# Eight attention heads in one loop body: fixed output weights, transposed features, one tile in eight turned by TensorE

**Trace summary.** How to read it: one execution, slowest core, us unless ns; L and a number is a source line. 1 busy time by engine, 2 the same in 40 slices (tenths; PEclk the granted TensorE clock), 3 DMA queues, 4 the chain that set the end, 5 groups by cost and what they waited for, 6 DMA issues and landing times. The chain is left out here.

```text
span 3429.9 us, 57614 instructions
## 1 busy us (share of the span) xinstructions
PE 2828.0 (82%) x14852; PEld 1472.3 (43%) x14852; DVE 2511.8 (73%) x4206; ACT 2390.2 (70%) x2995; POOL 1979.6 (58%) x1051
## 2 busy tenths in 40 slices
PE   8884666666687599999999999999997886894996
PEld 5562111111144355555555555555554454453553
DVE  1255999999933778888888888888886898325666
ACT  1234888888832688888888888888886675223665
POOL 1004999999910477777777777777775001003655
PEclk9566999999955699999999999999999998895998
DMA  4103777777710399999999999999997000000000
GB/s 147 29 24 92 209 210 206 207 208 209 208 48 13 67 178 183 183 183 184 183 183 183 183 183 183 183 185 183 183 183 142 1 0 26 2 1 16 7 3 25
DMA packets 1141872, 431.27 MB, mean 126 GB/s; under 512 B 1104368, under 2 KB 1105456, under 8 KB 1141040
## 3 DMA queue, kind: packets, MB, share of 16 engines
q1 hardware_dynamic: 1141808, 430.47, 58.6%
HBM read 153.48 MB, written 6.29 MB: 47 GB/s over the span
## 5 line engine op out<-in xcount | busy, mean ns | idle before, releaser
L1203 POOL TENSOR_TENSOR Ln<-Z,Hn 128x1024 f16<-128x1024 f32 x512 | 1093.5, 2136 | 349.6 <-ACT Hn L1363 345.7
L1412 DVE CUSTOM_DVE_ANT_0 Z<-psS,neg 128x1024 f32<-128x1024 f32 x512 | 625.1, 1221 | 170.4 <-PE psS L1248 147.5
L1353 ACT ACTIVATE Z<-Z,nb,TS 128x1024 f32<-128x1024 f32 x512 | 630.6, 1232 | 128.8 <-DVE nb L1422 127.6
L724 POOL TENSOR_TENSOR X<-elu,cc 128x1024 f32<-128x1024 f32 x256 | 611.3, 2417 | 39.2 <-DVE elu L786 17.7
L1363 ACT ACTIVATE Hn<-Z 128x1024 f16<-128x1024 f32 x512 | 541.2, 1057 | 53.3 <-ACT Z L1353 39.3
L1248 PE MATMUL psS<-XT,GT 128*128 (+1 forms) x2048 | 528.5, 381 | 4.3 <-DVE mx L1412 1.5
L1264 PE MATMUL psAtt<-EH,XP 128*128 128x512 f16 x1024 | 391.5, 382 | 62.8 <-DMA EL<-Ln 60.7
L1265 PE MATMUL psAtt<-EL,XP 128*128 128x512 f16 x1024 | 390.8, 382 | 0.0
L807 ACT ACTIVATE elu<-v,aggP 128x1024 f32<-128x1024 f32 x256 | 294.1, 1149 | 89.8 <-DVE v L778 83.2
L741 PE MATMUL psB<-BS,SEL 128*128 (+1 forms) x512 | 162.4, 400 | 235.1 <-DVE v L778 217.5
L778 DVE SCALAR_TENSOR_TENSOR v<-hT,aggP,psB 128x1024 f32<-128x1024 f32 x256 | 325.5, 1271 | 25.2 <-PE psB L741 24.8
(11 more groups left out here) (312 smaller groups left out, 4943.9 us busy)
## 6 DMA issues: line engine op xcount, KB each, us to landing
cc<-coef_rows SPq DMA_DIRECT2D x512, 256.0 KB, 3.9
EH<-Hn SPq DMA_TRANSPOSE x512, 3.3
EL<-Ln SPq DMA_TRANSPOSE x512, 3.3
adjT<-in_adjT SPq DMA_DIRECT2D x1, 4096.0 KB, 20.0
adjn<-in_adj SPq DMA_DIRECT2D x8, 512.0 KB, 3.7
xTi<-in_xT SPq DMA_DIRECT2D x4, 512.0 KB, 8.1
adjT<-adjH SPq DMA_DIRECT2D x1, 2048.0 KB, 9.6
xT_batch<-in_xT SPq DMA_DIRECT2D x8, 256.0 KB, 3.7
```

Source lines behind the costliest of these rows:

```text
L724: pool.tensor_tensor(out=y[:, k, :], in0=el[:, k, :], in1=cc[:, k, :], op=ALU.mult)\
L1203: pool.tensor_tensor(out=Ln[:, r, :], in0=Z[:, r, :], in1=Hn[:, r, :], op=ALU.subtract)\
L1353: act.activation(Z[:, r, :], Z[:, r, :], ACT.Exp, bias=nb[:, r:r + 1], scale=TS[q][:, 0:1], accum_out=rs[q][:, t:t + 1]).then_inc(S["exps" ...
L1412: dve.tensor_tensor_reduce(out=Z[:, r, :], in0=psS[t % 2][:, :], in1=neg[:, t, :], scale=1.0, scalar=LOWEST, op0=ALU.add, op1=ALU.max, acc ...
```

**Timings so far.**

- time, median of 3 runs: 3431.84 us (3430.2 to 3432.55)
- profiled execution, time: 3431.64 us
- profiled execution, span: 3429.9 us
- busy: TensorE, VectorE, ScalarE, GpSimd: 2828.0, 2511.8, 2390.2, 1979.6 us
- mean granted TensorE clock: 0.909 of full speed
- first and last start of the low part on GpSimd: 1168.6 and 2629.1 us

**Computes.**

```python
B, N, D, HEADS = 8, 1024, 64, 8          # hidden width of a head: 128
h = x @ W                                # one W for each head
s = einsum('bnd,bmd->bnm', h, h) * graph
s = where(s == 0.0, NEG_INF, s)
a = softmax(s, axis=2)
head = einsum('bnm,bmd->bnd', a, h) + b
x = leaky_relu(concat(heads), 0.01)      # 8 graphs x 1024 nodes x (8*128)
out = gat_layer(x, graph, W_out, b_out)  # W_out: 1024 x 64
```

**Patch.** The loop over units becomes a loop over graphs with the eight heads unrolled in its body (the first and the last graph stand outside the loop), so each head reads its columns of the table `tab` directly and GpSimd's copies of them are gone. The transposed inputs of all graphs are no longer held in SBUF: they are written to DRAM in the preparation and read back for each graph. The output features are kept transposed in `H2T`, with the linear and the ReLU share on two halves of the partitions, by two products of 64 columns for a half unit instead of eight; a new stage `l1_rows` adds the two halves and turns the result into rows of nodes. ScalarE makes the scaled inverse sums and their high part, GpSimd the low part. GpSimd makes the high part of tiles 0 and 4 of a unit, and TensorE with VectorE turns the high part of tile 7 in place of a DMA.

```diff
         Ms = m.sb("Ms", [P, HEADS, D])
         top = m.sb("top", [P, 4, HEADS])
-        bb = m.sb("bb", [P, HEADS, P])
...
+            @block.sync
+            def _(sp):
+                for b in range(B):
+                    sp.wait_ge(S["xt_dve"] if b % 2 else S["xt_act"], b // 2 + 1)
+                    sp.dma_start(st["xT_rows"][cols(b), :], XTt[:, b, :]).then_inc(stored[b], 16)
+                for b in range(B):
+                    sp.wait_ge(stored[b], 16)
...
                     .then_inc(S["m_lo"], 1)
-                for b in range(B):
+                for b in range(1, B, 2):
                     dve.wait_ge(S["xt_ps"], b + 1)
-                    dve.tensor_copy(st["XT2"][D:P, b, :], psX[b % 2][D:P, :]).then_inc(S["xt_dve"], 1)
...
             def _(act):
                 act.wait_ge(S["m_ps"], 1)
                 act.activation(Ms[:, :, :], psM[:, :, :], ACT.Abs).then_inc(S["m_abs"], 1)
-                for b in range(B):
+                for b in range(0, B, 2):
                     act.wait_ge(S["xt_ps"], b + 1)
-                    act.activation(st["XT1"][D:P, b, :], psX[b % 2][0:D, :], ACT.Copy).then_inc(S["xt_act"], 1)
-                    act.activation(st["XT1"][0:D, b, :], psX[b % 2][0:D, :], ACT.Copy).then_inc(S["xt_act"], 1)
+                    act.activation(XTt[:, b, :], psX[b % 2][:, :], ACT.Copy).then_inc(S["xt_act"], 1)
...
         neg = c["neg"]
-        TS = [m.sb(f"TS{q}", [P, 2]) for q in range(2)]
-        TW = [m.sb(f"TW{q}", [P, TAB]) for q in range(2)]
+        XT1 = [m.sb(f"XT1{k}", [P, N], F16) for k in range(2)]
+        XT2 = [m.sb(f"XT2{k}", [P, N], F16) for k in range(2)]
         GT = [m.sb(f"GT{q}", [P, N], F16) for q in range(2)]
...
+            for k in range(HEADS):
+                unit(0, k)
+            with eng.Fori(1, B - 1) as b:
+                for k in range(HEADS):
+                    unit(b, k)
+            for k in range(HEADS):
+                unit(B - 1, k)
...
+                def stage(b, k):
+                    reach(sp, S["scores"], NT * HEADS * b if k else NT * (HEADS * (b - 1) + 4))
                     apart(sp, c)
-                    sp.dma_start_transpose(EH[half][:, :, cols(r)], Hn[:, r, :]).then_inc(hi_turned[r], 16)
-                    sp.wait_ge(S["lo"], g + 1)
+                    for n, X12 in enumerate((XT1, XT2)):
+                        for rows in (slice(0, D), slice(D, P)):
...
+                        apart(sp, c)
+                    if t not in BY_PE:
+                        wait_high(sp, u, t)
+                        apart(sp, c)
+                        sp.dma_start_transpose(EH[half][:, :, cols(r)], Hn[:, r, :]).then_inc(hi_turned[r], 16)
+                    sp.wait_ge(S["lo"], NT * u + t + 1)
                     apart(sp, c)
                     sp.dma_start_transpose(EL[half][:, :, cols(r)], Ln[:, r, :]).then_inc(lo_turned[r], 16)
...
+                def high(u, t):
+                    pool.wait_ge(S["exps"], NT * u + t + 1)
+                    wait_high_free(pool, u, t)
+                    apart(pool, c)
+                    pool.tensor_copy(Hn[:, t % 4, :], Z[:, t % 4, :]).then_inc(S["hi_pool"], 1)
...
+                def sums_low(i):
+                    pool.wait_ge(S["rinv_sc"], i + 1)
+                    pool.wait_ge(S["rinv_hi"], i + 1)
+                    apart(pool, c)
+                    pool.tensor_tensor(out=r16[:, 1, :], in0=rinv32[:, :], in1=r16[:, 0, :], op=ALU.subtract)\
+                        .then_inc(S["rinv"], 1)
...
+                        if t in BY_POOL and there(u):
+                            high(u, t)
+                        if t == 1 and there(u - 1):
+                            sums_low(2 * u - 1)
+                        if t == 5 and there(u):
+                            sums_low(2 * u)
+                        if there(u):
+                            low(u, t)
...
+                def turn_high(u, t):
+                    n = BY_PE.index(t)
+                    wait_high(pe, u, t)
+                    if n:
+                        pe.wait_ge(S["e_hi"], len(BY_PE) * u + n)
+                    elif there(u + 1):
+                        pe.wait_ge(S["gt"], u + 2)
+                    else:
+                        pe.wait_ge(S["e_hi"], len(BY_PE) * u)
+                    for j in range(NT):
+                        last = pe.transpose(psG16[:, cols(j)], Hn[:, t % 4, cols(j)], c["ident16"][:, :])
+                    last.then_inc(S["e_ps"], 1)
...
+                    reach(pe, S["h2"], i)
+                    pe.matmul(psY[:, :], tab[:, k, 0:HID], OT[:, :], start=True, stop=True).then_inc(S["y_ps"], 1)
+                def times_wout(i, k):
                     pe.wait_ge(S["y"], i + 1)
-                    for t in range(4):
-                        pe.matmul(psY[:, cols(t, D)], OT[:, cols(t)], TW[q][:, WLIN:WLIN + D], start=True, stop=False)
-                        last = pe.matmul(psY[:, cols(t, D)], yr[:, cols(t)], TW[q][:, WOUT:WOUT + D],
-                                         start=False, stop=True)
-                    last.then_inc(S["h2_ps"], 1)
...
+                def sums_high(i):
+                    act.wait_ge(S["inverted"], i + 1)
+                    reach(act, S["r_ps"], i)
+                    act.activation(rinv32[:, :], rinv[:, :], ACT.Copy, scale=SUM_SCALE).then_inc(S["rinv_sc"], 1)
+                    act.activation(r16[:, 0, :], rinv[:, :], ACT.Copy, scale=SUM_SCALE).then_inc(S["rinv_hi"], 1)
...
+                    _, k1 = shifted(b, k, -1)
+                    for t in range(NT):
+                        new = ahead(b, k, t)
                         if new:
                             exps(*new)
-                            high(new[0], new[2], first and t < 2)
-                        if t == 0 and not last:
+                        if t == 3 and there(u):
+                            sums_high(2 * u)
+                        if t == 7 and there(u):
+                            sums_high(2 * u + 1)
+                        if new and new[2] in BY_ACT:
+                            high(HEADS * new[0] + new[1], new[2])
+                        if t == 0 and there(u + 1):
                             g_high(u + 1)
...
+                def evict_high(u, t):
+                    dve.wait_ge(S["e_ps"], len(BY_PE) * u + BY_PE.index(t) + 1)
+                    reach(dve, S["o_ps"], 2 * u)
+                    apart(dve, c)
+                    dve.tensor_copy(EH[1][:, :, cols(t % 4)], psG16.rearrange("p (j n) -> p j n", n=P))\
+                        .then_inc(S["e_hi"], 1)
+                def invert(i, q, half):
                     dve.wait_ge(S["exps"], 4 * i + 4)
-                    if not early:
-                        dve.wait_ge(S["r_ps"], i)
-                    dve.reciprocal(rinv[:, :], rs[q][:, 4 * half:4 * half + 4]).then_inc(S["rinv32"], 1)
-                    dve.wait_ge(S["rinv32"], i + 1)
-                    dve.scalar_tensor_tensor(out=r16[:, 0, :], in0=rinv[:, :], scalar=SUM_SCALE, in1=rinv[:, :],
-                                             op0=ALU.mult, op1=ALU.max).then_inc(S["rinv_hi"], 1)
-                    dve.wait_ge(S["rinv_hi"], i + 1)
-                    dve.scalar_tensor_tensor(out=r16[:, 1, :], in0=rinv[:, :], scalar=SUM_SCALE, in1=r16[:, 0, :],
-                                             op0=ALU.mult, op1=ALU.subtract).then_inc(S["rinv"], 1)
...
+                def add_h2(i, b, k, half):
+                    dst = H2T[:, b, cols(half, HALF)]
                     dve.wait_ge(S["h2_ps"], i + 1)
-                    dve.tensor_tensor(out=dst, in0=dst, in1=psY[:, 0:4 * D].rearrange("p (t f) -> p t f", f=D),
-                                      op=ALU.add).then_inc(S["h2"], 1)
...
+def l1_rows(nc, c, H2T, H2):
...
+            @block.tensor
+            def _(pe):
+                pe.wait_ge(fold, 1)
+                for b in range(B):
+                    if b >= 4:
+                        pe.wait_ge((by_act, by_dve)[b % 2], b // 2 - 1)
+                    for t in range(NT):
+                        last = pe.matmul(ps[b % 4][:, t, :], H2T[:, b, cols(t)], FOLD[:, :], start=True, stop=True)
+                    last.then_inc(turned, 1)
+            @block.vector
+            def _(dve):
+                dve.tensor_tensor(out=FOLD[:, :], in0=c["ident"][:, 0:D], in1=c["ident"][:, D:P], op=ALU.add)\
+                    .then_inc(fold, 1)
+                for b in range(1, B, 2):
+                    dve.wait_ge(turned, b + 1)
+                    dve.tensor_copy(H2[:, :, b, :], ps[b % 4][:, :, :]).then_inc(by_dve, 1)
+            @block.scalar
...
+            st = dict(c, H2T=H2T, XP=mi.sb("XP", [P, NT, B, 2 * D], F16), M12=mi.sb("M12", [P, HEADS, D], F16),
+                      lin=mi.sb("lin", [P, 1]), tab=w["l1"]["tab"],
+                      xT_rows=nc.dram_tensor("xT_rows", [B * P, N], F16).ap())
             l1_prepare(nc, w, c, X, st)
             l1_heads(nc, c, st)
```

(236 more changed lines are left out.)

167 lines of the change are left out of this document (70 added, 97 removed).

**Outcome.** The kernel now needs 1.9% more time.

The changed kernel takes 3493.8 us (median of 4 runs, 3492.18 to 3500.04), the kernel before beside it 3431.02 us: 1.0187 times the time, 95% interval 1.0169 to 1.0204, so 62.8 us slower.

The account below looks back on a forecast made before the run. The prediction took TensorE as the bound: 61 us less over 64 units, about 16 us added by turning back into rows, about 5 gained in preparation, 50 us off in sum, rounded up a little to 3378 us, range 3335 to 3430.

Parts of the forecast that it names:

- TensorE is the bound, at 21.7 us of a unit of 22.86: In the heads: TensorE sets the pace, the in-order chain of the other engines close behind; 21.7 us becomes about 21.0.
- a floor at 20.8 us: DMA engines in the heads: transposes by DMA fall by one in 16, so their least time per unit drops to 20.8.
- What each engine would gain: Per unit in the heads: TensorE 21.7 to about 21.0 us, GpSimd 17.6 to near 19.6; ScalarE and VectorE gain room.
- 61 us less in the heads: Over the 64 units: a unit takes about 21.9 us with a gap of 0.9, so 61 us less.
- The fourfold loop body: Loop over units: a four times longer body stalls instruction supply, 11 us more, counted only in the case for slower.
- the path named for the other side: Heads: products don't overlap, TensorE pays 0.65 us more per unit, longer body stalls; 42 + 11 us more, 3485 us; slower 0.12.
- The turn back into rows: New stage turning output features into rows: adds 64 float32 products at 0.22 us and their start, about 16 us.
- Preparation gains about 5 us: Preparation, ahead of the heads: gains about 5 us.

**Why the prediction was wrong.**

**The main cause.** The change made the kernel 62.8 us slower (3431.02 to 3493.8). The heads run at the pace of the queue on SyncE that issues the DMA transposes, before the change and after it. One transpose more in each of the 64 units of the kernel before made it 88.8 us slower, 1.39 us each. The change takes one transpose in 16 out of this queue and lengthens the heads all the same, by 35.1 us, because it brings two things that hold the queue up: a loop body of eight units instead of two, and the features' transfers. With both taken out of the changed kernel (which then has the weights of two heads only and lacks the constant share of the output) the heads took 1390.8 us, 69.7 less than the 1460.5 before. The long body put back cost 66.9 us, and the transfers put back 37.9: -69.7 + 66.9 + 37.9 = +35.1. The rest of the 62.1 us of span is the new stage that turns the features into rows, with the rest of the program behind the heads 25.6 us longer, and 1.4 us ahead of the heads.

**"TensorE is the bound, at 21.7 us of a unit of 22.86": wrong, and this is the first step that failed.** TensorE's 760.95 busy us of 800 looked like a bound, but 95% busy is also what an engine shows that has nearly as much work as the one that sets the pace. The row to believe was the DMA share of 0.97 beside it, and the timeline of SyncE's queue, where a transpose started every 1.36 to 1.44 us without a break: 16 x 1.43 = 22.9 us, the length of the unit to 0.1 us. The prediction had the figure, called it a floor at 20.8 us after the change, and then put nothing more on it. The bound by itself moved the forecast little, as the next steps show; what turned its sign was that two things which hold up a full queue stood at nothing in the sum, the longer loop body (66.9 us) and the transfers (37.9 us).

**What each engine would gain: right, and without effect.** TensorE was forecast at 21.0 us per unit and had 20.9 (699.60 us for 33.4 units). The two products of 64 columns on the two halves of the partitions overlap as forecast: 71.8 us for 67 pairs, 1.07 us a pair, against 1.12 for such a pair in an earlier layer. GpSimd's conversion of 1024 columns took 1.037 us, forecast 1.1, and GpSimd was busy for 19.3 us per unit, forecast 19.6. A unit still took 24.0 us in that stretch.

**"61 us less in the heads": near the right size by luck.** The heads gave 69.7 us where neither transfers nor a long body stood in the way, but not through TensorE. 64 places in the queue at 1.43 us are 92 us, and the time between two DMAs of the queue grew from 23.0 us for 128 transposes to 24.9 for 120, some 26 us over 64 units. The 61 us also rest on a slip: TensorE's idle time per unit was taken as 0.9 us "as now", and 22.86 - 21.7 is 1.1, which would have given about 48 us.

**The features' transfers from DRAM: missing from the sum.** The diff issues them on the same queue, four for every four heads, 2.5 us in one piece. The only wait that the trace puts down to their data is one of TensorE ahead of the heads, 9.7 us, but in a full queue a DMA costs its place, whoever waits: reading the features back once for the whole program, so leaving out 14 of the 16 groups of transfers, took 39.1 us off the changed kernel (3493.8 to 3454.66).

**The fourfold loop body: nothing in the sum, 11 us in the path named for the other side, measured at 67 to 83.** In the kernel before, eight units in the loop's body instead of two, with no other change than two more semaphore increments in a unit, cost 82.7 us; in the changed kernel without transfers the short body took off 56.6 us of the whole and 66.9 of the heads. The trace shows both ways in which it costs. Blocks of instructions come through the same 16 DMA engines as the transposes: 27 of them in 8 units of the changed loop, and the transposes then stand 8.8 us beyond their usual 1.235 each, where it was 2.0 with no block in the loop. And at the jump back many blocks are fetched at once, seven in 6 us at one of them, and the queue issues nothing for over 4 us.

The trace of the changed kernel with the features read once shows how the two share the cost (starts of the first low part's transpose of each unit): a unit with the jump took 28.3 us, the other units of the loop 22.6, and the units of the loop with the short body 21.8. So of some 12 us more for 8 units, 6.5 lie in the unit with the jump and 5.6 in the other seven. In the queue's records of 8 units the same kernel has 7.3 us more of stretched transposes than the one with the short body and 4.7 us more between DMAs. Behind a jump the granted TensorE clock was lower too: 0.72 from 1732 to 1738 us in the changed kernel, and 0.97 over the 800 us, where it was 1.00 before; what that adds was not tried apart.

Code without the jump was not dear. In the same kernel the first and the last graph stand outside the loop, and a unit there took 21.8 us, though 2.2 blocks are fetched in it, nearly as many as in the loop away from the jump (2.4). Its transposes stood 1.3 us beyond 1.235 each, and 1.9 us between the DMAs instead of 3.2 made up for that; why the gaps are shorter there stays open.

The Trainium skill, in "Runtime: NRT & Kernel Launch", section "Instruction fetch mechanics", says that a taken branch whose target lies outside the window of two pages forces a fetch before execution goes on; the idle queue at the jump agrees. The same section of the Trainium skill calls the cost of crossing a block of 16 KiB mostly hidden. Here it was not: the crossing stretched the transpose that it met from 1.24 to 1.87 us. That section of the Trainium skill also counts branches as a reason to prefer full unrolling. No kernel here was unrolled whole; the units in straight-line code, 21.8 us against 22.6 and 28.3 in the long loop, agree with it, and what cost 82.7 us was a longer body that still had its jump.

**The turn back into rows: forecast 16 us, measured 28.5.** The pitch of 0.22 us for a float32 product of 64 columns was taken from the heads, where the granted clock is 1.00. Windows of the changed kernel around the end of the heads:

```profile
2640.00:2670.00 30.00, 26.30 (x138) 11.05 (x136) 19.00 (x40) 22.54 (x37) 25.07 (x16) 1.00 1.02 183
2670.00:2686.00 16.00, 9.58 (x28) 2.92 (x28) 3.28 (x6) 1.38 (x2) 0.00 (x0) 0.89 0.19 36
2686.00:2714.50 28.50, 26.77 (x128) 26.58 (x128) 2.99 (x5) 2.39 (x4) 0.00 (x0) 0.53 0.00 1
```

TensorE waited for long stretches from 2670 to 2686 us, and the stage behind ran at a granted clock of 0.53, near the lower level of 1.2 GHz: 8 products took 3.41 us, 0.43 each, twice the 0.22 read at the upper one (2.4 GHz). The whole stage took 28.5 us, from 2686.48 to 2714.96. About 2.9 us came back elsewhere, so that the program behind the heads is 25.6 us longer.

**"Preparation gains about 5 us": it ended 1.4 us later.** The copies are indeed fewer, but their result goes to DRAM and comes back: the stores begin at 1136.49 us, the loads at 1146.78, and the loads are issued until 1152.4. TensorE waits 9.7 us for what is read back. No gain is left: with the same stores and loads, the changed kernel without its 14 later groups of transfers reached the heads at 1168.6 us, as the kernel before did.

**What to carry to other kernels.**

When an engine looks 95% busy, look for a queue that is full before you call the engine the bound: read the starts of the DMAs one after another, multiply their pitch by their number per unit, and if that is the unit's length, every DMA and every fetched block of instructions is on the critical path, whoever waits for it. Then a loop body of eight units instead of two is not free (82.7 us here with nothing else changed), and an early load costs its time in the queue (2.7 us for each group of four). And price a new stage behind a lull at the clock that rows behind such a lull show (0.53 here), not at that of the busy stage next to it.

**What the runs showed of the hardware that was not expected.**

A transpose of 128x1024 float16 stood in SyncE's queue for at least 1.23 us in every kernel, and from 0.6 us after the fetch of one block of 16 KB of instructions began, the rate of all 16 DMA engines was about 10 GB/s for two slices of half a microsecond, where it had been some 200. The blocks are 0.6% of the time of the DMA engines by the DMA view of the changed kernel from 1700 to 2500 us, and the stretched transposes 8.8 of 192.2 us, 4.6%.

Whether the pitch of 1.36 to 1.44 us is set by the issue of a transpose or by the DMA engines, whose share is 0.95 to 1.04 in all these kernels, stays open: no run told them apart. What speaks for a part of the issue is that the gaps between two DMAs depend on the code: in straight-line code of the changed kernel (the first and the last graph) a low part's transpose typically starts 1.37 to 1.38 us after the high part's (medians of a unit), in its loop 1.42 to 1.46, for the same transfers.
